# Six of sixteen window products of the first attention on GpSimd instead of four

**Profiler page.** One profiled execution on the slowest core, in us unless ns is written; L12 is line 12 of the kernel. 1 busy time (PEld: TensorE's weight loads), 2 busy tenths in 40 slices (PEclk: granted clock), 3 DMA queues, 4 the chain that ended last, 5 costly groups with the idle time before them and its releaser, 6 DMA issues.

```text
span 914.0 us, 19401 instructions
## 1 busy us (share of the span) xinstructions
PE 780.6 (85%) x7201; PEld 509.6 (56%) x7201; DVE 734.0 (80%) x1062; ACT 282.3 (31%) x501; POOL 413.2 (45%) x458
## 2 busy tenths in 40 slices
PE   4678889888889988888988859999999379999896
PEld 1354566465546646654664556777777345555552
DVE  4789899988999898899898774688882378888874
ACT  2122222222222222222222103444444244444452
POOL 4416543653554365346435514466661434444321
PEclk8889999999999999999999988999999779999999
DMA  7101120211112021000000044545453333333210
GB/s 243 58 15 69 58 69 11 69 57 39 42 57 69 11 69 57 34 11 23 23 11 13 1 157 138 163 163 170 162 161 116 124 91 92 92 96 100 92 47 35
DMA packets 32078, 71.01 MB, mean 78 GB/s; under 512 B 6128, under 2 KB 6256, under 8 KB 31792
## 3 DMA queue, kind: packets, MB, share of 16 engines
q1 hardware_dynamic: 25424, 49.88, 15.5%
q0 software_dynamic: 6320, 20.71, 8.1%
q10 hardware_dynamic: 304, 0.01, 0.0%
HBM read 49.88 MB, written 20.71 MB: 77 GB/s over the span
## 4 chain that ended last, share of the span: by engine, by line
PE 56%; DVE 21%; issue 7%; ACT 4%; POOL 1%; DMA 1%; DVEq 1%; ACTq 0%; POOLq 0%
PE ps L1191 52%; DVE w_exp L797 5%; PE ps L1195 4%; DVE stats L758 2%; DVE X L1095 2%; DVE w_exp L827 2%; DVE X L837 2%; ACT work L606 1%; ACT work L590 1%; DVE work L775 1%; ACT w_exp L730 1%; DVE w_exp L1146 1%; DVE w_exp L1156 1%; POOL w_exp L425 1%; DVE w_exp L1152 1%
## 5 line engine op out<-in xcount | busy, mean ns | idle before, releaser
L1191 PE MATMUL ps<-w_exp,work 128*32 128x256 f32 (+1 forms) x1494 | 201.7, 409 | 39.6 <-DVE w_exp L797 39.1
L1191 PEld LDWEIGHTS ps<-w_exp,work 128*32 128x32 f32 (+1 forms) x1494 | 115.1, 137 | 88.9 <-DVE w_exp L797 48.2
L827 DVE TENSOR_TENSOR w_exp<-ps,work 128x1024 f32<-128x1024 f32 x128 | 150.7, 1219 | 14.9 <-PE ps L1191 10.6
L425 POOL TENSOR_TENSOR w_exp<-w_exp 128x512 f32<-128x512 f32 x96 | 119.9, 1272 | 31.5 <-DVE w_exp L827 29.8
L797 DVE SCALAR_TENSOR_TENSOR w_exp<-ps,bias_att,work 128x1024 f32<-128x1024 f32 (+1 forms) x80 | 116.0, 1485 | 11.0 <-ACT work L575 6.9
L1191 PE MATMUL ps<-w_exp,w_att 64*64 64x256 f32 (+1 forms) x1312 | 99.3, 391 | 25.3 <-ACTq L642 13.2
L1191 PE MATMUL ps<-work,w_shared 128*128 128x128 f32 x1024 | 119.7, 278 | 0.0
L1191 PEld LDWEIGHTS ps<-work,w_shared 128*128 128x128 f32 x1024 | 116.8, 193 | 0.0
L1191 PE MATMUL ps<-work 32*128 32x256 f32 (+1 forms) x1152 | 91.8, 391 | 20.3 <-DVE w_exp L827 12.6
L509 POOL DMA_INDIRECT work<-x_rows,work x47 | 78.8, 1677 | 65.4 <-PE ps L1195 58.9
L1191 PEld LDWEIGHTS ps<-work 32*128 32x128 f32 (+1 forms) x1152 | 62.6, 188 | 58.5 <-DVE w_exp L827 40.5
(11 more groups left out here) (150 smaller groups left out, 1096.4 us busy)
## 6 DMA issues: line engine op xcount, KB each, us to landing
y_slots<-work SPq DMA_DIRECT2D x47, 256.0 KB, 2.3
ctx_t<-in_ctx SPq DMA_DIRECT2D x32, 256.0 KB, 2.6
w_exp<-in_w_gu SPq DMA_DIRECT2D x16, 512.0 KB, 3.8
X<-in_x SPq DMA_DIRECT2D x16, 256.0 KB, 4.0
w_exp<-in_w_dn SPq DMA_DIRECT2D x16, 256.0 KB, 4.3
x_rows<-work SPq DMA_DIRECT2D x16, 256.0 KB, 2.0
out<-w_exp SPq DMA_DIRECT2D x16, 256.0 KB, 2.0
w_shared<-in_w_sgu SPq DMA_DIRECT2D x1, 2048.0 KB, 9.2
```

Of the source, the lines that this page charges most:

```text
L425: pool.tensor_tensor(z[:, 0:SLOT // 4], z[:, 0:SLOT // 4], z[:, SLOT // 4:SLOT // 2], ALU.add).then_inc(s.pairs_added, 1)
L827: dve.tensor_tensor(half_slot(n).rearrange("p (w c t) -> p c w t", w=GW, c=4), ps[:, bank:bank + 2, :].rearrange("p b (h w t) -> p (b h) w ...
L1191: return pe.matmul(out, lhsT, rhs, start=start, stop=stop, **kw)
```

**Timings so far.**

| | before |
|---|---|
| time, median of 3 | 917.56 us (915.91 to 918.35) |
| the profiled execution | 915.7 us, span 914.0 us |
| mean granted clock of TensorE | 0.968 |
| TensorE matmul busy | 780.6 us (85%) |
| VectorE busy | 734.0 us (80%) |
| GpSimd busy | 413.2 us (45%) |
| ScalarE busy | 282.3 us (31%) |
| chain that ended last | TensorE 56%, VectorE 21%, issue 7%, ScalarE 4%, GpSimd 1% |

**Reference program.**

```python
q = Wq @ layernorm(x) + bq;  k = Wk @ cond + bk;  v = Wv @ cond + bv
k_win, v_win = windows of 16 positions of the padded k, v       # per head: d x t x 16
dots = einsum('bhdt,bhdtw->bhtw', qh, k_win) * scale
attn = softmax(dots, axis=-1)
out  = einsum('bhtw,bhdtw->bhdt', attn, v_win)
x = x + tanh(g) * (Wo @ out + bo)                               # then the mixture of experts
```

**Patch.** VectorE's last step of products (group 3) covers two windows instead of four. GpSimd makes the other two: the first behind its four products of group 2, once TensorE has read group 0, the second behind the root of the residual's statistics. TensorE waits for both of them, and for VectorE's, ahead of group 3; the count of GpSimd's products is cleared there, and no longer at group 2.

```diff
-QK_STEPS = ((0, 0, 2, 0), (0, 2, 2, 2), (1, 0, 2, 4), (1, 2, 2, 6), (0, 0, 4, 12))
+QK_STEPS = ((0, 0, 2, 0), (0, 2, 2, 2), (1, 0, 2, 4), (1, 2, 2, 6), (0, 0, 2, 12))
@@ GpSimd
+            def multiply_last(i, n):
+
+                if n == 2:
+                    pool.wait_ge(s.d_done, 4 * i + 1)
+                at = 3 * GW + n
+                pool.tensor_tensor(zr[0][:, n * T:(n + 1) * T], q, k_pad[:, at:at + T], ALU.mult).then_inc(s.pool_qk_done, 1)
+
             def turn(i, before2=True, before=True, after=True):
                 multiply_windows(i)
+                multiply_last(i, 2)
                 if before:
                     root()
+                multiply_last(i, 3)
                 if before2:
                     pool.wait_ge(s.b_normed, i)
                     add_ffn(i - 2)
@@ TensorE, scores(i, g)
                 if g == POOL_GROUP:
                     pe.wait_ge(s.pool_qk_done, GW)
-                    pe.sem_clear(s.pool_qk_done)
                 else:
                     pe.wait_ge(s.qk_done, QK_OF_GROUP[g])
                 if g == 3:
+                    pe.wait_ge(s.pool_qk_done, GW + 2)
                     pe.sem_clear(s.qk_done)
+                    pe.sem_clear(s.pool_qk_done)
```

**After the run.** Run time stayed within half a per cent, down by 0.49%.

The changed kernel takes 912.44 us (median of 4 runs, 911.10 to 913.75) against 917.95 us before (4 runs, 915.91 to 919.55): ratio 0.9951, 95% interval 0.9936 to 0.9966, so 5.5 us are gone.

A forecast was written before the change was run, and what follows sets the result against it. It took first-layer turns to be bound by TensorE, which waits before group 3 for VectorE's four-window product. Fifteen turns at 0.3 to 0.4 us give about 5 us, the first up to 1 us more: 912.0 us, range 909.0 to 921.0.

The forecast's parts named there:

- this mechanism: Ahead of group 3, TensorE's 0.29 us wait for VectorE's product goes; 0.3 to 0.4 us a turn with weight-load restart.
- TensorE gains far less than the 1.07 us that VectorE saves: Ahead of group 3, TensorE is busy with the residual's transposes until 276.99 and waited only 0.29 us for the product.
- The risk of the residual addition: VectorE's addition beside GpSimd's fourth product: taken to go first when that ends, the fifth then running to about 272.05.
- The rival of 930 us: GpSimd's fifth product delays the residual addition 1.15 us; a turn loses 0.85 us, fifteen about 13 us; chance of slower 0.27.
- the first turn, which has no transposes: First turn of the first layer: gains up to 1 us more, on top of the fifteen turns' about 5 us.
- fifteen turns with transposes: First layer's turns with residual transposes: each gains 0.3 to 0.4 us, about 5 us over fifteen.

**Why the prediction came out as it did.**

**The main cause.** Before, TensorE stood 0.29 us in the turns of the first layer behind the transposes of the residual, waiting for VectorE's four-window product. With two windows moved to GpSimd that product ends ahead of the transposes and the wait is gone. The products of group 3 start 0.58 us after the transposes start, before it was 0.94 us, so the wait and the restart of the weight loads behind it were worth 0.36 us (TensorE's weight loads stood 0.52 us ahead of group 3 before, 0.17 us after). Behind group 3 TensorE has no idle time from 277.27 to 288.67 us in the kernel before. A turn fell from 31.67 to 31.31 us, and fourteen turns of 0.36 us are 5.0 of the 5.5 us measured (917.95 to 912.44 us). The prediction said 912.0 us by this mechanism, with 0.3 to 0.4 us a turn. Two runs show that it is this wait and not VectorE's load: with three windows left on VectorE the kernel took 912.30 us and a turn 31.31, with only one window (and one left out) 912.60 us and 31.31. That the time came within 0.5 us of the forecast is in part luck: in 12 further runs the kernel before had a median of 916.63 us, 1.3 us lower. The turn is the better witness.

**Where the rest of VectorE's saving went.** The prediction said that TensorE gains far less than the 1.07 us that VectorE saves, because of the transposes. That held: VectorE's idle time before the softmax's maximum rose from 4.0 to 13.2 us in 13 turns, 0.71 us each. With three of the four transposes left out, the change is worth 0.69 us a turn (31.67 to 30.98 us), and without the change leaving them out is worth nothing (31.67 us with four and with one).

**The risk of the residual addition.** The prediction took it that the residual addition of VectorE, which has both inputs in SBUF and stands until GpSimd's fourth product ends, would go ahead of the fifth product. It did: in the changed kernel it ends 0.55 us after the fourth product, its median is 1.121 us (1.115 before), and the fifth product takes 1.54 us. That it stands until GpSimd's product ends shows in all seven traces, in 15 additions of each: they start 0.48 to 0.59 us before the end of the fourth product and all end 0.54 to 0.56 us behind it. One that starts later is shorter by about as much: in the kernel before the addition at 46.62 starts 0.49 us before that end and takes 1.04 us, the one at 269.78 starts 0.57 us before it and takes 1.11 us. The sixteenth, the last of the layer, takes 0.69 us; beside it GpSimd only fills a buffer (a memset, with no input). VectorE's normalisation behind it starts 0.98 us before the end of a GpSimd addition and takes 1.26 us, where its median is 0.537 us. Two other kinds of VectorE's instructions are not held there: two products from q in PSUM take 2.48 us beside GpSimd's and 2.44 us with none of its products beside, and in the changed kernel the statistics of X take 0.69 us beside the fifth product, and 0.69 us in the kernel before with none beside. These lines of the kernel before show it:

```profile
42.50 4.61 POOL L453 TENSOR_TENSOR w_exp<-work 128x512 f32<-128x512 f32 x4 [0.59 <-ACT work L575]
...
46.62 1.04 DVE L837 TENSOR_TENSOR X<-X,work 128x512 f32 x1 [0.26 <-ACT work L606]
...
266.37 2.48 DVE L797 SCALAR_TENSOR_TENSOR w_exp<-ps,bias_att,work 128x1024 f32<-128x1024 f32 x2 [0.28 <-PE ps L1191]
...
271.03 0.69 DVE L758 BATCH_NORM_STATS2 stats<-X 128x6 f32 x1
...
271.96 2.44 DVE L797 SCALAR_TENSOR_TENSOR w_exp<-ps,bias_att,work 128x1024 f32<-128x1024 f32 x2
...
525.43 1.26 POOL L430 TENSOR_TENSOR X<-X,work 128x512 f32<-128x512 f32 x1
...
525.71 1.26 DVE L775 TENSOR_SCALAR work<-X,mv,rstd 128x512 f32<-128x512 f32 x1 [1.40 <-POOL rstd L418]
```

The rival of 930 us, in which GpSimd keeps the way to SBUF, needed its fifth product to go ahead of the waiting addition; in the 75 turns of five traces in which a product follows, none shows that. In a run where GpSimd made the two products on top, into a spare place, the addition took 1.12 us too, and the root held nothing up: the normalisation started 4.56 us after the addition, before 4.54 us.

**What was put wrong.** The prediction gave the first turn, which has no transposes, up to 1 us more. No such gain shows. TensorE itself is slow there: 16 products of group 0 take 1.93 us before and 1.94 us after, in the loop 1.07 us. The granted clock from 17 to 21 us is 0.50 in the kernel before and 1.00 in the changed one, so what makes it slow is not shown. It runs through groups 1 to 3 without idle time, so there was no wait for VectorE's product to take away; the maximum waits for TensorE (0.73 us before, 2.55 us after). Groups 1 to 3 took 3.83 us before and 4.59 us after, but 3.80 us with one window on VectorE and 4.78 us with the products only added, in no order by the change. The first residual addition, too, starts between 46.6 and 48.4 us over the seven kernels traced, in no such order.

The prediction also counted fifteen turns with transposes, and fourteen gained. In the first of them TensorE is slow again (32 products in 3.64 us, later 1.93 us; granted clock from 50 to 60 us 0.73 before, 0.66 after). Its transposes take 0.94 us instead of 0.66, and group 3 follows them without a wait already before: there was nothing to gain.

**What was more than needed.** The sixth product, the one behind the root, brings nothing: with one extra product of GpSimd alone the turn is as short (31.31 us).

**What to carry to other kernels.**

When work is taken from an engine, look at what the waiting engine does just ahead of the wait: its gain is the idle time before the instruction that waits (here 0.29 us, with the weight loads 0.36), not the work removed (1.07 us), and the rest turns up as idle time of the relieved engine. Move only as much as closes that wait. Before giving GpSimd more elementwise work beside VectorE, look in the trace for VectorE instructions in that stretch that end at a fixed distance behind GpSimd's, as the residual addition does here (0.54 to 0.56 us in seven traces).

**What the runs showed that was not expected.**

A waiting VectorE addition gets its turn between two back-to-back GpSimd products: GpSimd's next product is stretched (1.54 us, against 4.61 / 4 = 1.15 us and 1.27 us for the sixth), the addition is not delayed by a second one. By how much the next product is stretched is not explained: where GpSimd made one extra product only, of the last window, it took 1.73 us. And TensorE's start behind a VectorE product came 0.12 us later (0.27 instead of 0.15 us) in the kernel in which GpSimd only added products and group 3 has one more semaphore wait and one more clear in front of it. That these two are the cause is argued, as no run has them alone. That kernel is slower by a ratio of 1.0031 (1.0016 to 1.0046), of which fourteen turns of 0.12 us, 1.7 us, are about half. In the changed kernel, where the same two stand behind the transposes, TensorE shows no idle time ahead of group 3.
